# First down half of a gated cross-attention and expert block: GpSimd's and VectorE's work in another order

**Trace summary.** How to read it: one execution, slowest core, us unless ns; L and a number is a source line. 1 busy time by engine, 2 the same in 40 slices (tenths; PEclk the granted TensorE clock), 3 DMA queues, 4 the chain that set the end, 5 groups by cost and what they waited for, 6 DMA issues and landing times.

```text
span 991.7 us, 12392 instructions
## 1 busy us (share of the span) xinstructions
PE 947.9 (96%) x4562; PEld 440.7 (44%) x4562; DVE 486.3 (49%) x849; ACT 331.3 (33%) x449; POOL 304.8 (31%) x140
## 2 busy tenths in 40 slices
PE   4998999998889999999999999999999999999995
PEld 2466444443434444444444444444444444444442
DVE  6778786976643245274662246356553222211112
ACT  3678987842221122243231122233331122211111
POOL 4220121065572431242472422132772200001110
PEclk9999999998989999999999999999999999999998
DMA  8795984523414533332414443433324233200001
GB/s 318 262 353 213 392 331 140 149 66 106 106 43 128 207 128 122 108 107 65 128 43 129 159 147 130 130 86 85 92 79 128 86 106 106 64 1 21 9 14 42
DMA packets 63359, 127.15 MB, mean 128 GB/s; under 512 B 35250, under 2 KB 35378, under 8 KB 62146
## 3 DMA queue, kind: packets, MB, share of 16 engines
q1 hardware_dynamic: 62290, 124.04, 38.7%
q10 hardware_dynamic: 1008, 2.30, 0.7%
HBM read 100.96 MB, written 19.07 MB: 121 GB/s over the span
## 4 chain that ended last, share of the span: by engine, by line
PE 65%; issue 9%; DVE 5%; ACT 5%; DMA 4%; POOL 4%; POOLq 3%; SPq 2%; DVEq 1%; ACTq 1%
PE psS L1470 24%; PE psS L1411 16%; PE psR L1411 16%; PE psR L1480 6%; PE psP L1374 3%; DMA ring<-sim_scratch 2%; POOL ring L534 2%; DMA big<-in_w_fc 1%; POOLq L551 1%; ACT psP L747 1%; SPq L328 1%; DMA g_col<-in_g_ffn 1%; POOLq L545 1%; ACTq L718 1%; POOLq L549 1%
## 5 line engine op out<-in xcount | busy, mean ns | idle before, releaser
L1470 PE MATMUL psS<-big,hid 128*128 128x512 f16 x1536 | 337.5, 381 | 7.7 <-ACT y L694 7.7
L1470 PEld LDWEIGHTS psS<-big,hid 128*128 128x128 f16 x1536 | 150.5, 98 | 190.4 <-ACT y L694 8.7
L1411 PE MATMUL psS<-xT,ring 128*128 128x512 f16 (+1 forms) x912 | 191.6, 370 | 3.2 <-issue 2.2
L1411 PE MATMUL psR<-xT,ring 128*128 128x512 f16 (+1 forms) x912 | 191.9, 370 | 0.0
L1411 PEld LDWEIGHTS psS<-xT,ring 128*128 128x128 f16 x912 | 89.5, 98 | 102.5 <-issue 5.4
L1411 PEld LDWEIGHTS psR<-xT,ring 128*128 128x128 f16 x912 | 90.1, 99 | 97.9
L544 POOL TENSOR_TENSOR y<-y,lgb 128x1024 f32<-128x1024 f32 x15 | 39.2, 2611 | 250.5 <-ACT y L687 250.3
L1100 DVE SCALAR_TENSOR_TENSOR y<-psR,rw,y 128x1024 f32<-128x1024 f32 x15 | 19.2, 1283 | 143.2 <-PE psR L1480 139.7
L1480 PE MATMUL psR<-w,lgb 128*128 128x512 f16 x384 | 85.5, 379 | 0.0
L511 POOL TENSOR_TENSOR sides<-scr 128x1024 f32<-128x1024 f32 x12 | 29.5, 2458 | 148.3 <-DMA scr<-in_ctx 148.3
L534 POOL TENSOR_TENSOR ring<-f_buf,ring 128x1024 f32<-128x1024 f32 x18 | 40.1, 2230 | 106.7 <-ACT f_buf L655 64.6
(11 more groups left out here) (210 smaller groups left out, 996.2 us busy)
## 6 DMA issues: line engine op xcount, KB each, us to landing
ring<-pair_scratch SPq DMA_DIRECT2D x60, 512.0 KB, 3.4
ring<-sim_scratch SPq DMA_DIRECT2D x18, 504.0 KB
big<-in_w_up SPq DMA_DIRECT2D x8, 1024.0 KB, 6.9
out_rows<-y SPq DMA_DIRECT2D x15, 512.0 KB, 3.1
hid<-in_w_down SPq DMA_DIRECT2D x14, 512.0 KB, 7.0
big<-in_w_down SPq DMA_DIRECT2D x14, 512.0 KB, 8.0
pair_scratch<-ring SPq DMA_DIRECT2D x12, 512.0 KB, 7.2
scr<-in_ctx SPq DMA_DIRECT2D x9, 576.0 KB, 3.8
```

The lines of the kernel that those rows point to most:

```text
L1411: mm = pe.matmul(up_bank[t % NR][:, cols], rows[:, a, k, :], xT[:, k, b, cols], start=(k == 0 and a == 0 and b == 0), stop=(k == KB - 1 an ...
L1470: mm = pe.matmul(psS[:, HALF * h:HALF * h + HALF], hT[:, i, a, P * j:P * j + P], dn[:, i, b, HALF * h:HALF * h + HALF], start=(i == 0 and ...
```

**Starting point.**

- time, median of 3 runs: 993.29 us (990.42 to 993.41)
- time of the profiled execution: 993.53 us, span 991.7 us
- TensorE matmul busy: 947.9 us (96%)
- VectorE busy: 486.3 us (49%)
- ScalarE busy: 331.3 us (33%)
- GpSimd busy: 304.8 us (31%)
- first down half: about 181 to 318 us of the span

**Task.**

```python
# step 1: x <- x + tanh(g_xattn) * xattn(layernorm(x), ctx)
sim = cosine similarity of ctx's columns with their left neighbour, themselves, their right neighbour
inp = the three shifted copies of layernorm(x), each weighed by its row of sim
xattn = einsum('bit,oi->bot', inp, w_flat)
# step 2: x <- x + tanh(g_ffn) * ffn(layernorm(x))
rw     = sum of the top 2 of (h @ gate_w)
shared = relu(h @ up_w) ** 2 @ down_w
routed = ((h @ fc1_w) @ expert_w * rw) @ fc2_w
ffn    = layernorm(shared + routed) * ln_gamma + ln_beta
```

**Change tried.** In the first down half, GpSimd scales gamma and beta and adds beta to home's first row right after its first low half, before it weighs the next row, and adds beta to the other three rows of home after the low half of row 1. `finish` no longer adds beta. `finish` of row 1 moves ahead of the weighing for row 3. For row 1, ScalarE empties psS before it writes the high halves of row 2, and VectorE runs `take_r` and `y_stats` before it writes the low halves of row 2.

```diff
-            def finish(n, j, first=False):
+            def finish(n, j):
                 pool.wait_ge(y_nrm, BB * n + j + 1)
                 pool.tensor_tensor(y[:, :], y[:, :], gam, ALU.mult)
                 pool.drain()
-                if first:
-
-                    pool.tensor_tensor(y[:, :], y[:, :], bet, ALU.add)
-                    pool.drain()
                 pool.tensor_tensor(y[:, :], y[:, :], home[:, j, :], ALU.add)
                 pool.drain().then_inc(y_fin, 1)
@@ GpSimd, down_half
                 f_lo(m, 0)
+                if first:
+
+                    pool.wait_ge(gb_in, 32)
+                    pool.tensor_scalar(gam, gam, th[:, 1:2], 1.0, ALU.mult, ALU.mult)
+                    pool.tensor_scalar(bet, bet, th[:, 1:2], 1.0, ALU.mult, ALU.mult)
+                    pool.drain()
+                    pool.tensor_tensor(home[:, 0, :], home[:, 0, :], bet, ALU.add)
+                    pool.drain()
                 for j in range(BB):
+                    if first and j == 2:
+                        finish(n, 1)
                     if j < BB - 1:
                         weigh(m, j + 1)
                     if first and j == 0:
-                        pool.wait_ge(gb_in, 32)
-                        pool.tensor_scalar(gam, gam, th[:, 1:2], 1.0, ALU.mult, ALU.mult)
-                        pool.tensor_scalar(bet, bet, th[:, 1:2], 1.0, ALU.mult, ALU.mult)
-                        pool.drain()
-                        finish(n, 0, True)
+                        finish(n, 0)
                     if j > 0:
-                        if not first or j > 1:
-                            finish(n, j - 1, first)
+                        if not first or j > 2:
+                            finish(n, j - 1)
                         keep(m, j - 1)
-                    if first and j == BB - 1:
-
-                        pool.tensor_tensor(home[:, j, :], home[:, j, :], bet, ALU.add)
                     if j < BB - 1:
                         f_lo(m, j + 1)
+                    if first and j == 0:
+                        for i in range(1, BB):
+                            pool.tensor_tensor(home[:, i, :], home[:, i, :], bet, ALU.add)
+                        pool.drain()
@@ ScalarE, down_half
                         x_hi(m, j)
+                        if first and j == 1:
+                            take_s(n, j, phase_a)
                         if j < BB - 1:
                             f_his(m, j + 1)
                     if not (first and j == 0):
-                        take_s(n, j, phase_a)
+                        if not (first and j == 1):
+                            take_s(n, j, phase_a)
                         if phase_a or j < BB - 1:
                             finish(n, j)
@@ VectorE, down_half
                         combine(m, j)
                         x_lo(m, j)
+                        if first and j == 1:
+                            take_r(n, j)
+                            y_stats(n, j)
                         if j < BB - 1:
                             f_los(m, j + 1)
...
-                    if not (first and j == 0):
+                    if not (first and j < 2):
                         take_r(n, j)
                         y_stats(n, j)
```

**After the run.** The kernel now needs 1.3% less time.

The changed kernel takes 980.11 us (977.24 to 981.62, 4 runs) against 992.58 us of the kernel before beside it (990.42 to 993.41): a ratio of 0.9874, 95% interval 0.9856 to 0.9893. The profiled execution's span went from 991.7 to 979.7 us, 12.0 us less.

A forecast was written before the change was run, and what follows sets the result against it. TensorE, busy 96% of the span, was taken to bound the kernel. Of 16.9 us lost in the first down half, 2 us were left standing and one taken off for contention, giving 979.5 us, range 976 to 986.

The forecast's parts named there:

- The sum behind it: First down half: 16.9 us at most, less 2 us left standing, less one more for added contention early in the stage.
- three standstills of TensorE: Before row 1's cross-attention 4.01 us, row 2's shared product 2.78, row 3's 4.94; 11.73 us, plus 5.20 of clock loss.
- the wait at row 3: Before row 3's shared product: 4.94 us and 2.63 us of clock loss go, as row 1 is stored over 20 us earlier.
- That at row 2: Before row 2's shared product: the 2.78 us wait goes, since ScalarE empties psS before the weighing is needed.
- the wait ahead of row 1's cross-attention: Of 4.01 us about 2 stay: about 7 us leave GpSimd's low half's path, but VectorE's low halves end near 229.
- the clock loss behind the wait: Row 1's cross-attention: 18 matmuls take 6.62 us against 4.05; the 2.57 us lost were counted as gone.
- One microsecond taken off for contention: Deduction of one us from the 14.9 us gain, for added contention early in the stage.
- The way to slower: VectorE's low halves of row 2 behind late statistics, 15 to 20 us late: about 997 us; chance of slower 0.03.

The follow-up runs named there:

- further reordered version: Changed kernel with gamma and beta scaled after row 1's weighing, row 1's low half before row 0's finish, later beta additions, row 2's psS emptied earlier: 973.08 us.

**Why the prediction was right.**

The forecast of 979.5 us was met: 980.11 us measured. The sum behind it was a gain of 13.9 us; the span shrank by 12.0 and the median by 12.5. About half of the difference does not show in the time, since the kernel before ran 0.7 us below the 993.29 from which the sum was counted. The main cause is that TensorE no longer waits for the store of the first block's row 1: before, it stood still for 4.94 us ahead of row 3's shared product, and the 36 matmuls behind that took 10.50 us; after, it waits 0.56 us and they take 7.94. That is 6.9 of the 12.0 us by which the span shrank. With row 1's finish alone put back behind the weighing for row 3, the store came at 274.44 us, the wait was 6.76 us again with 2.41 us of slower matmuls behind it, and the kernel took 984.92 us. The wait ahead of row 2's shared product gave 2.78 us, the one ahead of row 1's cross-attention 2.2 us.

Point by point:

- The prediction summed three standstills of TensorE in the first down half and the slower matmuls after two of them to 16.9 us. Right: a further reordered version of the kernel, in which TensorE has none of these waits, took 973.08 us, 16.6 us under the kernel before beside it.
- It let the wait at row 3 go because row 1's store would come over 20 us earlier. Right: the store was issued at 260.99 instead of 281.35 us. That at row 2 was to go because psS is emptied before the high halves of the next row; it went, from 2.78 us to nothing.
- It left 2 us of the wait ahead of row 1's cross-attention standing, with VectorE's second low half still ending near 229 us, and counted the clock loss behind the wait as gone. This is the term that was mis-sized: 2.71 us stayed, and the 18 matmuls still took 5.75 us, 1.70 over full speed, so 4.4 us stayed. VectorE's second low half ended at 230.35 us. It was as long as before, 3.36 us, but began at 226.99 instead of 225.58. By the trace this comes from the load of gamma and beta: GpSimd waited 5.09 us for it, up to 206.54 us, and began weighing row 1 at 211.49 instead of 209.95. So its finish of row 0 ran into VectorE's subtraction at 221.00 (2.99 us instead of 1.35) and pushed the low halves back. That the low half got no shorter lies with the new additions of beta on GpSimd: it took 3.36 us beside them, and 1.21 us when the additions were made to wait for it (that kernel took 977.89 us, the changed one beside it 980.26, with intervals that overlap). One microsecond taken off for contention covered part of the 2.4 us by which this term was short.
- The way to slower that it named, VectorE's low halves of row 2 coming late behind the statistics of row 1, did not come true, but it is near: they ended at 256.86 us and TensorE wanted them at 259.30. In a version that gives TensorE two more steps of row 1's shared product to do ahead of row 1's cross-attention, its wait there fell to 1.19 us, but it did wait for the low halves of row 2, 0.94 us, and 2.21 us more at row 3; the time stayed the same (980.73 against 980.26 us).

What the prediction did not see is that the parts overlap. It gave each wait its own part of the change. But the move of gamma and beta, to which its sum gave 4.6 us at the first wait, is worth little within the whole: with it alone put back the kernel took 981.05 us (0.9913 of the kernel before, against 0.9874 and 0.9910 in the two measurements of the whole change). And the wait at row 3 goes with either of two parts alone: with beta added to home instead of in the finish (985.60 us, 5.3 under the kernel before) or with row 1's finish ahead of the weighing for row 3 (984.78 us, 6.1 under). The early emptying of psS with VectorE's early addition of the routed row, which removes the wait at row 2, is worth nothing alone (990.30 against 990.86 us): row 3 then waits 8.40 us instead of 4.94, since row 1's store sets its start. It pays once that store is early: with gamma, beta and the early finish but not these two, the kernel took 983.39 us (0.9942 of the kernel before, interval 0.9922 to 0.9962, which just meets that of the second measurement of the whole change, 0.9885 to 0.9934), and in its trace TensorE lost 8.8 us in the stage, against 5.0 and 4.0 with the whole change.

VectorE and GpSimd hold each other up here: the low half took 1.21 us alone and 3.36 us beside the additions, and the three additions 6.99 us alone and 8.92 us beside the low halves. In the trace of the changed kernel the first addition, begun at 225.95 us, ended 2.2 us after the first low half (229.27 against 227.06), the second low half 1.1 us after that addition (230.35), and the second addition 2.2 us after that low half (232.55): each came about its own length behind the other. The Trainium skill, in "SBUF — State Buffer", section "Who interferes with whom", says that a VectorE instruction with two inputs in SBUF contends with a GpSimd instruction that reads SBUF, and that the later one blocks; this trace agrees.

Open: measured again, on a chip where the kernel before took 989.69 us, the changed kernel took the same time (980.26 us), so the gain there was 9.4 us (ratio 0.9910, interval 0.9885 to 0.9934). The forecast time held there too, the forecast gain only to two thirds. No trace here shows the kernel before on that chip, so where its 2.9 us lie is not known; they need not lie in the first down half, since the span outside it varies from 851.3 to 855.3 us between the traces.

**What to carry to other kernels.**

When a stage has several standstills of the bottleneck engine in a row, look for what they share: here one y buffer, freed by one store, set when row 3 could start, and a wait removed ahead of it was waited out there. Remove the last wait of such a chain first; here the one ahead of it was worth something only then. Work moved into an engine's idle time can still slow another engine: put it where the other has nothing pressing, as the further reordered version (973.08 us) did by letting GpSimd wait for VectorE's two low halves and adding beta where it stood idle for a load.

**What the runs showed of the hardware.**

The granted clock did not follow the length of the standstill alone. After 1.89, 2.78 and 3.26 us of it the matmuls ran at full speed; after 2.03, 2.65 and 2.71 us they lost 1.70, 1.38 and 1.70 us, and after about 4.0 us sometimes 1.68 and sometimes 2.57. The stretch 225 to 240 us shows it by windows, with the mean granted clock in the third number from the end (1.00 is TensorE's upper level of 2.4 GHz throughout, less has part of the stretch at the lower, 1.2 GHz); first the changed kernel with row 1's finish late again (1.89 us of standstill):

```profile
225.00:240.00 15.00, 13.11 (x62) 5.79 (x60) 10.86 (x22) 4.70 (x6) 9.23 (x5) 1.00 0.45 144
```

then the changed kernel with row 1's emptying of psS and addition of the routed row late again (2.03 us):

```profile
225.00:240.00 15.00, 12.97 (x54) 5.37 (x52) 9.38 (x21) 3.78 (x5) 9.73 (x5) 0.89 0.46 143
```

and then the kernel before with beta added to home and not in the finish (3.26 us):

```profile
225.00:240.00 15.00, 11.74 (x55) 5.18 (x54) 8.97 (x21) 3.88 (x5) 11.58 (x6) 1.00 0.44 140
```

So a short wait can cost its length or nearly double, and one trace does not tell which. The Trainium skill, in "TensorE: Matmul & The Clock Gate", section "Part 1: The HAM clock gate (the "warmup" mystery)", says of a kernel's first matmuls that the number of them at the lower clock varies from run to run for the same kernel. The spread behind a standstill agrees: 2.57 us after 4.01 us in the kernel before, 1.68 us after 3.99 in a version that has the same code up to there and differs from it only behind (row 1's psS emptied early).

GpSimd had gamma and beta from 203.10 us in one trace and from 206.54 in another of the same code up to that point. Beta's load was issued 1.93 us earlier in the first of them (195.13 against 197.06 us) and took 7.9 us to land instead of 9.4; gamma's, issued just ahead of it, took 6.7 and 7.3 us.
